# A recommendation tower on one core: unsplit products of four chunks on GpSimd, and a tile's row numbers added one multiplication sooner

## The chip, the cores and the metric

The kernel runs on one core of a Trainium2 chip. The metric is the device time of one execution in microseconds (us). The page and the trace come from one profiled execution; three timed runs stand beside it. Instructions run on five engines: TensorE (PE in the rows, with its weight loads on a row of their own, PEld), VectorE (DVE), ScalarE (ACT), GpSimd (POOL) and SyncE (SP), each in its own program order, with semaphores between them.

## The reference

39 embedding rows of 16 floats are looked up for each of 512 samples. Three layers of a compressed interaction network follow, then a small perceptron on their sums. In the core of it, `x0` has the shape batch x 39 x 16:

```python
for idx, (W, b) in enumerate(params):
    z = jnp.einsum('bhd,bkd,hks->bsd', x0, xk, W) + b[None, :, None]
    z = jax.nn.relu(z)
    if idx != n_layers - 1:
        half = z.shape[1] // 2
        xk = z[:, :half, :]
        direct.append(z[:, half:, :])
    else:
        direct.append(z)
logit = jnp.sum(jnp.concatenate(direct, axis=1), axis=-1)
...
h = jnp.concatenate([z, dense_ctx], axis=1)
h = jnp.maximum(h @ W_top1 + b_top1, 0.0)
h = jnp.maximum(h @ W_top2 + b_top2, 0.0)
y = h @ W_top3
```

A layer therefore multiplies each of 39 rows with each row of `xk` (39 of them in layer 0, by symmetry 780 pairs, and 64 in layers 1 and 2) and contracts the products with 128 columns of weights.

## The kernel before, in words

**Tiles and chunks.** The batch is cut into 16 tiles of 32 samples; with 16 numbers per sample a tile has N = 512 columns. The products of a layer are laid out in chunks of 128 partitions x 512 columns: 7 chunks in layer 0, 20 in layers 1 and 2, of which the last has only 64 rows. `x0_pairs` holds for each chunk the `x0` factor, in five quads of four chunks that SP loads; `xk` comes from the layer before.

**Two kinds of product.** A chunk of kind "p" (plain) is multiplied in full by POOL (`multiply`, L318 to L323) from `xk_sb`, and PE takes it as ordinary fp32 (L632). A group of kind "s" (split) has two chunks: DVE multiplies it into PSUM from `xk_ps` (L544), ACT rounds it into `prod_hi` (L431), DVE forms the remainder `prod_lo` (L553), and PE adds four products of `prod_hi` (L641) and then two of `prod_lo` (L646). PE waits for `hi_ready` ahead of the four and for `lo_ready` ahead of the two.

**Order within a layer.** `GROUPS` (L63 to L67) lists the groups of each layer by kind, first chunk and number of chunks; PE's `contract` walks that list, and POOL and DVE each take their own kind in the same sequence. Layers 1 and 2 begin with a split group and go on with a plain pair. POOL's products go through a ring of `PLAIN_RING` places; POOL waits on `plain_used` for a place.

**Order over layers.** In a tile PE runs layer 1, then layer 0 of the next tile, then layer 2 (`tile`, L664 to L686). ACT empties an accumulator with `evacuate`. At the end of layer 1 it writes `xk_ps` (L445, L446), then `xk_sb` (L447, L448), then `direct01` (L454), and only then comes to the roundings of layer 2's first split groups. DVE's order in layer 2 is: product 0, product 1, remainder 0, product 2, remainder 1, a sum, product 3 and so on, since `split` in PSUM has two places (L605 to L610).

**Gathers.** POOL also issues the gathers of embedding rows: for tile t + 3 during tile t, ten of them (L313), after a small addition that forms the row numbers (`number_rows`, L302 to L308). `GATHERS_AFTER` says which gathers follow which multiplication. Gathered rows are stored to `x0_scratch` by SP and loaded back as `x0_pairs` and `x0_other`.

**First and last tile.** In tile 0 the last four gathers for tile 2 and all of tile 3's lie between POOL's products. In tile 15 there is no layer 0; PE runs the first matmuls of the perceptron in its place.

Of the kernel before, what the change touches and what calls it, by code (L numbers as in the profile page):

```python
# [29 lines left out]
P = 128  # L30
BATCH, FIELDS, DIM = 512, 39, 16
# [20 lines left out]
GJ = 10  # L52
# [23 lines left out]
PL = [len(of_kind("p", layer)) for layer in range(3)]  # L76
S_TILE, P_TILE = sum(S), sum(PL)
SPLIT_RING = 4
PSUM_RING = 2
PLAIN_RING = 5  # L80
assert P_TILE % PLAIN_RING == 0


# [4 lines left out]
assert GROUPS[2][-1][0] == "s"  # L88
assert CHUNKS0 <= EARLY_QUADS * QUAD

GATHERS_AFTER = [(0, 1), (1, 2), (2, 3), (3, 4), (4, 9), (9, 9), (9, 9), (9, GJ), (GJ, GJ), (GJ, GJ)]

FIRST_GATHERS = GJ - PL[1]
FIRST_GATHERS_AFTER = [(0, 0)] * PL[1] + [(0, 8), (8, 8), (8, 9), (9, 9), (9, GJ), (GJ, GJ)]
assert len(GATHERS_AFTER) == len(FIRST_GATHERS_AFTER) == P_TILE
H1, H2 = 512, 256
EARLY = 2

# [1 line left out]
def build(nc, tables, ids, w0, w0_mirror, w1, w2, cin_bias, dense, wt1, bt1, wt2, bt2,  # L100
# [5 lines left out]
    with ExitStack() as ctx:  # L106
        def sb(name, shape, dt=F32):
            return ctx.enter_context(nc.sbuf_tensor(name, shape, dt))
# [9 lines left out]
        x0_other = sb("x0_other", [P, 2, N])  # L118
        xk_sb = sb("xk_sb", [P, 2, N])
        direct01 = sb("direct01", [P, N])  # L120
        direct2 = sb("direct2", [P, N])
        plain = sb("plain", [P, PLAIN_RING, WIDE, N])
        prod_hi = sb("prod_hi", [P, SPLIT_RING, WIDE, N], F32R)
        prod_lo = sb("prod_lo", [P, SPLIT_RING, WIDE, N], F32R)

# [2 lines left out]
                staging[:, CHUNKS0 + CHUNKS:CHUNKS0 + 2 * CHUNKS, :]]  # L128
        w0m_sb = staging[:, CHUNKS0 + 2 * CHUNKS:2 * CHUNKS0 + 2 * CHUNKS, :]

        w_plain = [sb(f"w{i}_plain", [P, PL[i], WIDE, LAYER]) for i in range(3)]

        w_hi = [sb(f"w{i}_hi", [P, S[i], WIDE, LAYER], F32R) for i in range(3)]
        w_lo = [sb(f"w{i}_lo", [P, S[i], WIDE, LAYER], F32R) for i in range(3)]
# [15 lines left out]
        split = ctx.enter_context(nc.psum_tensor("split", [P, PSUM_RING, WIDE, N], F32))  # L150


        h1 = plain[:, 0:2].rearrange("p a b n -> p (a b) n")
        h2 = plain[:, 2]
        idle = TILES % 2
        acc_h1 = [acc[idle][:, :], xk_ps[idle][:, :], split[:, 0, 0, :], split[:, 0, 1, :]]
        acc_h2 = [split[:, 1, 0, :], split[:, 1, 1, :]]
        acc_y = xk_ps[1 - idle][0:1, :]
# [27 lines left out]
        y_ready, y_copied, y_stored = sem("y_ready"), sem("y_copied"), sem("y_stored")  # L186
# [114 lines left out]
        def _(pool):  # L301
            def number_rows(t, odd):  # L302

                pool.tensor_tensor(rows_now[:, odd, :],
                                   ids_sb[:, t + 1, :] if isinstance(t, int) else
                                   ids_sb[:, bass.ds(t + 1, 1), :].rearrange("p o j -> p (o j)"),
                                   ids_sb[:, 0, :], ALU.add).then_inc(row_numbers, 1)
                pool.wait_ge(row_numbers, 1)  # L308

            def gather(odd, j):  # L310

                parts = P if j < GJ_FULL else REST_GP
                pool.indirect_dma_start(  # L313
                    gathered[0:parts, odd, j * DIM:(j + 1) * DIM], None, tables,
                    bass.IndirectOffsetOnAxis(ap=rows_now[0:parts, odd, j:j + 1], axis=0)
                ).then_inc(rows_in[odd], 16)

            def multiply(layer, i, g, parity):  # L318

                c, k = of_kind("p", layer)[i]  # L320
                xk = x0_other if layer == 0 else xk_sb
                nc.gpsimd.tensor_tensor(plain[:, plain_buffer(g), 0:k, :], x0_pairs[:, parity, c:c + k, :],  # L322
                                        over_chunks(xk[:, parity, :], k), ALU.mult).then_inc(plain_ready, 1)  # L323

            def gather_tile(t, rows=GJ):
                number_rows(t, t % 2)
                pool.sem_clear(row_numbers)
                for j in range(rows):
                    gather(t % 2, j)

# [11 lines left out]
            def tile(t, parity, half):  # L342


                p = at(pool, t, P_TILE, PL[0])
                quads = at(pool, half, QUAD_INC, QUAD_INC)
                next_quads = at(pool, half, QUAD_INC, QUAD_INC * (1 + parity))
                next_other = at(pool, half, OTHER_INC, OTHER_INC * (1 + parity))
                ahead, odd = 3, 1 - parity
                first = isinstance(t, int) and t == 0  # L350
                gathers = not (isinstance(t, int) and t + ahead >= TILES)

                stored = at(pool, half, STORED_INC, STORED_INC * (1 + parity))
                steps = [(1, i) for i in range(PL[1])]
                if not is_last(t):
                    steps += [(0, i) for i in range(PL[0])]
                steps += [(2, i) for i in range(PL[2])]
                for n, (layer, i) in enumerate(steps):
                    if layer and not i:
                        pool.wait_ge(xk_in_sbuf[layer], t + 1)  # L360
                    if layer == 1:
                        pool.wait_ge(quad_in[parity][of_kind("p", 1)[i][0] // QUAD], quads)
                    if layer == 0 and not i:
                        pool.wait_ge(other_in[1 - parity], next_other)
                    if layer == 0:
                        pool.wait_ge(quad_in[1 - parity][of_kind("p", 0)[i][0] // QUAD], next_quads)

                    if not (isinstance(p, int) and p + n < PLAIN_RING):
                        pool.wait_ge(plain_used, p + (n + 1 - PLAIN_RING))
                    multiply(layer, i, n, parity if layer else 1 - parity)  # L370
                    if first and n < PL[1]:
                        gather(0, FIRST_GATHERS + n)
                    for j in range(*(FIRST_GATHERS_AFTER if first else GATHERS_AFTER)[n]) if gathers else ():
                        if not j:
                            pool.wait_ge(x0_stored[odd], stored)
                            number_rows(at(pool, t, 1, ahead), odd)
                            pool.sem_clear(row_numbers)
                        gather(odd, j)

            tile(0, 0, 0)  # L380
# [8 lines left out]
        def _(act):  # L389
# [120 lines left out]
                act.wait_ge(h2_ready, m + 1)  # L510
                nc.scalar.activation(h2[:, m, :], acc_h2[m], ACT.Relu, bias=bt2_sb[:, m:m + 1]).then_inc(h2_relu, 1)
            act.wait_ge(y_ready, 1)
            nc.scalar.copy(y_sb[:, :], acc_y).then_inc(y_copied, 1)
            act.wait_ge(y_copied, 1)
            act.dma_start(y, y_sb[:, :]).then_inc(y_stored, 16)
            act.wait_ge(y_stored, 16)

        @block.vector
# [248 lines left out]
```

## Time and profile before

| what | value |
|---|---|
| median of the three runs | 656.38 us (654.56, 656.47, 656.38) |
| profiled execution, its own time | 654.86 us |
| its span, first to last instruction | 653.0 us |
| PE busy | 609.8 us, 93% of the span |
| DVE busy | 553.4 us, 85% |
| POOL busy | 518.8 us, 79% |
| ACT busy | 348.8 us, 53% |
| mean granted TensorE clock | 0.995 |

The busy shares are averages over a start of some 33 us without matmuls, sixteen tiles and an end. In the rows a time is counted from the first instruction. A matmul's start is recorded while the one before still streams, and its end is modelled, so the distance from one start to the next tells what one costs. A row "x4" merges four like instructions: its first number is the start of the first, its second the time to the end of the last.

### The profile page before, as it was taken

To read this page: it belongs to the slowest core of one execution; us is meant where nothing else is said; L and a number is where in the kernel's file an instruction comes from. 1 tells how busy PE (TensorE), PEld (TensorE's weight loads), DVE (VectorE), ACT (ScalarE), POOL (GpSimd) and SP (SyncE) were. 2 spreads that over 40 slices of the span, in tenths; PEclk is the share of its full clock that TensorE was granted. 3 is DMA by queue.
4 is the path that set the end of the run, shared out by engine and by line. 5 is a ranking of instruction groups with operands and counts; after the bars stand their busy time and mean duration, and the time that the engine had idled before them with its cause. 6 is when DMAs were issued, how large, how long until landed. Compare 5 with 4: busy or idle time off the path is not lost.

```text
span 653.0 us, 7604 instructions
## 1 busy us (share of the span) xinstructions
PE 609.8 (93%) x2004; PEld 371.4 (57%) x2004; DVE 553.4 (85%) x498; ACT 348.8 (53%) x442; POOL 518.8 (79%) x340
## 2 busy tenths in 40 slices
PE   0069899999999999999999999999999999999998
PEld 0046556565656656565656666565656656665553
DVE  1379969999999999999999999999999999999450
ACT  2445636455554747455555747465655647465322
POOL 5678999989899998989899898989898956648150
PEclk9989999999999999999999999999999999999999
DMA  9588191735527190725537190826546280802000
GB/s 221 177 271 305 31 323 21 264 102 170 196 99 265 25 337 4 280 85 182 183 128 236 43 321 3 299 66 203 162 144 221 66 295 0 323 15 70 0 1 0
DMA packets 75053, 100.19 MB, mean 153 GB/s; under 512 B 16065, under 2 KB 30529, under 8 KB 75042
## 3 DMA queue, kind: packets, MB, share of 16 engines
q1 hardware_dynamic: 65248, 94.18, 42.2%
q10 hardware_dynamic: 4674, 4.60, 2.7%
q0 software_dynamic: 5120, 1.29, 1.8%
q8 instruction: 4, 0.07, 0.0%
q14 instruction: 7, 0.06, 0.0%
HBM read 94.04 MB, written 6.00 MB: 153 GB/s over the span
## 4 chain that ended last, share of the span: by engine, by line
PE 87%; POOL 8%; issue 2%; DMA 2%; SPq 1%; ACT 0%; POOLq 0%
PE acc L632 39%; PE acc L641 30%; PE acc L646 15%; POOL gathered L313 5%; POOL plain L322 3%; PE split L701 1%; DMA gathered<-tables,rows_now 1%; DMA x_scratch<-gathered 1%; PE split L656 1%; DMA ids_sb<-ids 0%; PE acc L656 0%; SPq L249 0%; PE xk_ps L656 0%; PE split L652 0%; PE xk_ps L706 0%
## 5 line engine op out<-in xcount | busy, mean ns | idle before, releaser
L322 POOL TENSOR_TENSOR plain<-x_pairs,xk_sb 128x1024 f32<-128x1024 f32 x144 | 341.1, 2393 | 56.1 <-ACT xk_sb L436 55.1
L431 ACT CAST prod_hi<-split 128x1024 fp32r<-128x1024 f32 x224 | 223.8, 1014 | 200.0 <-DVE split L544 196.7
L544 DVE TENSOR_TENSOR split<-x_pairs,xk_ps 128x1024 f32<-128x1024 f32 x224 | 273.4, 1228 | 33.4 <-ACT xk_ps L436 7.6
L632 PE MATMUL acc<-plain,w_plain 128*128 128x512 f32 (+1 forms) x608 | 292.2, 600 | 3.3 <-POOL plain L322 3.3
L553 DVE TENSOR_TENSOR prod_lo<-split,prod_hi 128x1024 fp32r<-128x1024 f32 x224 | 272.4, 1220 | 24.8 <-ACT prod_hi L431 24.8
L641 PE MATMUL acc<-prod_hi,w_lo 128*128 128x512 f32 x448 | 226.2, 505 | 37.7 <-ACT prod_hi L431 37.7
L313 POOL DMA_INDIRECT gathered<-tables,rows_now x160 | 154.3, 964 | 47.1 <-issue 32.7
L641 PE MATMUL acc<-prod_hi,w_hi 128*128 128x512 f32 x448 | 177.0, 395 | 0.0
L632 PEld LDWEIGHTS acc<-plain,w_plain 128*128 128x128 f32 (+1 forms) x608 | 112.4, 189 | 102.2 <-issue 85.4
L641 PEld LDWEIGHTS acc<-prod_hi,w_lo 128*128 128x128 f32 x448 | 85.0, 190 | 102.6 <-issue 88.4
L646 PE MATMUL acc<-prod_lo,w_hi 128*128 128x512 f32 x448 | 141.0, 396 | 0.0
L641 PEld LDWEIGHTS acc<-prod_hi,w_hi 128*128 128x128 f32 x448 | 85.1, 190 | 40.3 <-issue 27.0
L646 PEld LDWEIGHTS acc<-prod_lo,w_hi 128*128 128x128 f32 x448 | 83.4, 189 | 22.1 <-DVE prod_lo L553 3.8
L436 ACT ACTIVATE direct<-acc,bias 64x512 f32<-64x512 f32 (+1 forms) x48 | 32.9, 685 | 55.4 <-PE acc L646 54.6
L436 ACT ACTIVATE xk_sb<-acc,bias 64x512 f32<-64x512 f32 x64 | 43.6, 681 | 4.0 <-PE acc L646 3.2
L436 ACT ACTIVATE xk_ps<-acc,bias 64x512 f32<-64x512 f32 x32 | 20.8, 650 | 14.7 <-PE acc L646 14.5
L560 DVE TENSOR_REDUCE logits<-direct 128x512 f32 (+1 forms) x32 | 21.6, 676 | 7.5 <-ACT direct L436 7.5
L322 POOL TENSOR_TENSOR plain<-x_pairs,x_other 128x512 f32<-128x512 f32 x16 | 20.7, 1293 | 3.7 <-DMA x_pairs<-x_scratch 3.4
L535 DVE TENSOR_TENSOR w_lo<-x_pairs,w_hi 128x256 fp32r<-128x256 f32 x14 | 5.0, 420 | 10.2 <-ACT w_hi L412 10.2
L464 ACT COPY xk_ps<-x_other 128x512 f32<-128x512 f32 x16 | 9.5, 595 | 5.0 <-DMA x_other<-x_scratch 5.0
L451 ACT COPY xk_ps<-xk_sb 128x512 f32<-128x512 f32 x16 | 9.4, 590 | 0.5
L701 PE MATMUL split<-plain,wt_sb 128*128 128x512 f32 x16 | 7.0, 592 | 0.0
(31 smaller groups left out, 43.0 us busy)
## 6 DMA issues: line engine op xcount, KB each, us to landing
x_pairs<-x_scratch SPq DMA_DIRECT2D x80, 1024.0 KB, 7.0
x_scratch<-gathered SPq DMA_DIRECT2D x64, 72.0 KB
gathered<-tables,rows_now POOLq DMA_INDIRECT x160
x_other<-x_scratch SPq DMA_DIRECT2D x32, 80.0 KB
x_other<-x_scratch SPq DMA_DIRECT2D x16, 96.0 KB
x_scratch<-gathered SPq DMA_DIRECT2D x64, 6.0 KB
wt_sb<-wt ACTq DMA_DIRECT2D x2, 512.0 KB, 4.5
x_scratch<-gathered SPq DMA_DIRECT2D x16, 54.0 KB
```

The lines of the kernel that those rows point to most:

```text
L313: pool.indirect_dma_start(gathered[0:parts, odd, j * DIM:(j + 1) * DIM], None, tables, bass.IndirectOffsetOnAxis(ap=rows_now[0:parts, odd, ...
L322: nc.gpsimd.tensor_tensor(plain[:, plain_buffer(g), 0:k, :], x0_pairs[:, parity, c:c + k, :], over_chunks(xk[:, parity, :], k), ALU.mult). ...
L431: nc.scalar.copy(prod_hi[:, buf, 0:k, :], split[:, psum_buffer(g), 0:k, :]).then_inc(hi_ready, 1)
L436: return nc.scalar.activation(out, acc_in, ACT.Relu, bias=bias[rows, layer:layer + 1])
L464: nc.scalar.copy(xk_ps[parity][:, :], x0_other[:, parity, :]).then_inc(xk_in_psum[0], 1)
L544: nc.vector.tensor_tensor(split[:, psum_buffer(g), 0:k, :], x0_pairs[:, parity, c:c + k, :], over_chunks(xk_ps[parity][:, :], k), ALU.mult ...
L553: nc.vector.tensor_tensor(prod_lo[:, buf, 0:k, :], split[:, psum_buffer(g), 0:k, :], prod_hi[:, buf, 0:k, :].bitcast(F32), ALU.subtract).t ...
L560: nc.vector.tensor_reduce(logits[:, which, columns], direct[:, :].rearrange("p (b d) -> p b d", d=DIM), AX.X, ALU.add).then_inc(free, 1)
L632: last = nc.tensor.matmul(out, w_plain[layer][0:rows, g, j, :], plain[0:rows, slot, j, :], start=start, stop=False)
L641: nc.tensor.matmul(out, w[layer][:, g, j, :], prod_hi[:, buf, j, :], start=start, stop=False)
L646: last = nc.tensor.matmul(out, w_hi[layer][:, g, j, :], prod_lo[:, buf, j, :], start=False, stop=(n == len(GROUPS[layer]) - 1 and j == k - 1))
L701: last = nc.tensor.matmul(acc_h2[m], wt2_sb[:, c, m * P:(m + 1) * P], h1[:, c, :], start=(c == 0), stop=(c == H1 // P - 1))
```

## The change

`GROUPS` of layers 1 and 2 now holds plain groups of four chunks, with one pair left over in layer 2, and every layer begins with two split groups. The number of plain and split chunks in each layer stays as it was (8 and 12 in layer 1, 10 and 10 in layer 2), and so do the four, two and one matmuls that each of them costs. The ring of plain places has three places of four chunks instead of five of two. A tile has six POOL multiplications instead of ten, so the lists of gathers are rewritten to go with them. `number_rows` no longer waits for its own result; it is issued ahead of a multiplication and its result is waited for behind that multiplication, just ahead of the gathers. The perceptron's `h1` and `h2` take other places of the ring, and `y_sb` lies in `x0_other`, which makes room for the larger ring.

```diff
-          [("s", 0, 2), ("p", 2, 2), ("s", 4, 2), ("p", 6, 2), ("s", 8, 2), ("s", 10, 2),
-           ("p", 12, 2), ("s", 14, 2), ("p", 18, 2), ("s", 16, 2)],
-          [("s", 0, 2), ("p", 2, 2), ("s", 4, 2), ("p", 6, 2), ("s", 8, 2), ("p", 10, 2),
-           ("s", 12, 2), ("p", 14, 2), ("p", 18, 2), ("s", 16, 2)]]
+          [("s", 0, 2), ("s", 2, 2), ("p", 4, 4), ("s", 8, 2), ("s", 10, 2), ("p", 16, 4), ("s", 12, 2), ("s", 14, 2)],
+          [("s", 0, 2), ("s", 2, 2), ("p", 4, 4), ("s", 8, 2), ("p", 16, 4), ("s", 10, 2), ("p", 14, 2), ("s", 12, 2)]]
+PLAIN_WIDE = 4
...
-PLAIN_RING = 5
+PLAIN_RING = 3
...
-GATHERS_AFTER = [(0, 1), (1, 2), (2, 3), (3, 4), (4, 9), (9, 9), (9, 9), (9, GJ), (GJ, GJ), (GJ, GJ)]
-
-FIRST_GATHERS = GJ - PL[1]
-FIRST_GATHERS_AFTER = [(0, 0)] * PL[1] + [(0, 8), (8, 8), (8, 9), (9, 9), (9, GJ), (GJ, GJ)]
+GATHERS_AFTER = [(0, 2), (2, 4), (4, 9), (9, 10), (GJ, GJ), (GJ, GJ)]
+
+FIRST_GATHERS = 6
+FIRST_GATHERS_AFTER = [(0, 0), (0, 0), (0, 8), (8, 9), (9, GJ), (GJ, GJ)]
+
+REST_GATHERS_AFTER = [(FIRST_GATHERS, FIRST_GATHERS + 2), (FIRST_GATHERS + 2, GJ)]
...
-        plain = sb("plain", [P, PLAIN_RING, WIDE, N])
+        plain = sb("plain", [P, PLAIN_RING, PLAIN_WIDE, N])
...
+
+            def rows_are_numbered():
                 pool.wait_ge(row_numbers, 1)
+                pool.sem_clear(row_numbers)
...
+                    after = (FIRST_GATHERS_AFTER if first else GATHERS_AFTER)[n] if gathers else (0, 0)
+                    begins = after[0] == 0 and after[1] > 0
+                    if begins:
+                        pool.wait_ge(x0_stored[odd], stored)
+                        number_rows(at(pool, t, 1, ahead), odd)
                     multiply(layer, i, n, parity if layer else 1 - parity)
                     if first and n < PL[1]:
-                        gather(0, FIRST_GATHERS + n)
-                    for j in range(*(FIRST_GATHERS_AFTER if first else GATHERS_AFTER)[n]) if gathers else ():
-                        if not j:
-                            pool.wait_ge(x0_stored[odd], stored)
-                            number_rows(at(pool, t, 1, ahead), odd)
-                            pool.sem_clear(row_numbers)
+                        for j in range(*REST_GATHERS_AFTER[n]):
+                            gather(0, j)
+                    if begins:
+                        rows_are_numbered()
+                    for j in range(*after):
                         gather(odd, j)
```

**The start of layer 2 on PE.** In the loop over tiles, from the first product of layer 2's first split group on. `acc1` is the accumulator, `w2_lo`, `w2_hi` and `w2_plain` are layer 2's weights, and the brackets name the semaphore that the row waits for. Before:

```order
L641 MATMUL acc1<-prod_hi,w2_lo 128x512 [waits hi_ready]
L641 MATMUL acc1<-prod_hi,w2_hi 128x512
L641 MATMUL acc1<-prod_hi,w2_lo 128x512
L641 MATMUL acc1<-prod_hi,w2_hi 128x512
L646 MATMUL acc1<-prod_lo,w2_hi 128x512 [waits lo_ready]
L646 MATMUL acc1<-prod_lo,w2_hi 128x512
L629 REGISTER_ALU
L632 MATMUL acc1<-plain,w2_plain 128x512 [waits plain_ready]
L632 MATMUL acc1<-plain,w2_plain 128x512
```

And in the changed kernel, whose rows count eight lines more, from the second split group on, which there follows the first at once:

```order
L654 MATMUL acc1<-prod_lo,w2_hi 128x512 [waits lo_ready]
L654 MATMUL acc1<-prod_lo,w2_hi 128x512
L646 REGISTER_ALU
L649 MATMUL acc1<-prod_hi,w2_lo 128x512 [waits hi_ready]
L649 MATMUL acc1<-prod_hi,w2_hi 128x512
L649 MATMUL acc1<-prod_hi,w2_lo 128x512
L649 MATMUL acc1<-prod_hi,w2_hi 128x512
L654 MATMUL acc1<-prod_lo,w2_hi 128x512 [waits lo_ready]
L654 MATMUL acc1<-prod_lo,w2_hi 128x512
L637 REGISTER_ALU
L640 MATMUL acc1<-plain,w2_plain 128x512 [waits plain_ready]
L640 MATMUL acc1<-plain,w2_plain 128x512 x3
```

The plain pair that lay between the first and the second split group has moved behind the second, and has become four chunks. A row of a plain product here stands for two matmuls in the trace.

**Layer 2 on POOL.** In the loop over tiles, from the wait for layer 2's `xk_sb` on; the row of L313 or L317 is the tile's last gather. Before:

```order
L369 REGISTER_ALU [waits xk2_in_sbuf]
L322 TENSOR_TENSOR plain<-x0_pairs,xk_sb 128x1024 [waits plain_used]
L369 REGISTER_ALU
L322 TENSOR_TENSOR plain<-x0_pairs,xk_sb 128x1024 [waits plain_used]
L369 REGISTER_ALU
L322 TENSOR_TENSOR plain<-x0_pairs,xk_sb 128x1024 [waits plain_used]
L313 DMA gathered<-tables,rows_now 96x16
```

And now:

```order
L373 REGISTER_ALU [waits xk2_in_sbuf]
L326 TENSOR_TENSOR plain<-x0_pairs,xk_sb 128x2048 [waits plain_used]
L317 DMA gathered<-tables,rows_now 96x16
L373 REGISTER_ALU
L326 TENSOR_TENSOR plain<-x0_pairs,xk_sb 128x2048 [waits plain_used]
L373 REGISTER_ALU
L326 TENSOR_TENSOR plain<-x0_pairs,xk_sb 128x1024 [waits plain_used]
```

The last gather now follows the first multiplication of layer 2 instead of the third, and two multiplications in a tile's layer 2 are 2048 columns wide.

## Rows read from the trace of the kernel before

**Rows 1.** The page's first part: engine, busy us, share of the span, instructions.

```profile
PE 609.8 (93%) x2004; PEld 371.4 (57%) x2004; DVE 553.4 (85%) x498; ACT 348.8 (53%) x442; POOL 518.8 (79%) x340
```

**Rows 2.** The chain that ended last, by engine.

```profile
PE 87%; POOL 8%; issue 2%; DMA 2%; SPq 1%; ACT 0%; POOLq 0%
```

**Rows 3.** The waits of the whole span: total us, times, longest.

```profile
PE acc L641 <- ACT prod_hi L431: 37.7, 2, 33.2
PEld acc L646 <- DVE prod_lo L553: 3.8, 16, 0.2
PE acc L632 <- POOL plain L322: 3.3, 2, 2.9
POOL plain L322 <- ACT xk_sb L436: 55.1, 14, 15.4
```

**Rows 4.** Windows: busy us (records) of PE, PEld, DVE, ACT, POOL; granted clock; DMA.

```profile
44.30:49.70 5.40, 5.35 (x11) 3.25 (x11) 5.19 (x5) 2.43 (x3) 5.06 (x4) 0.50 0.67 220
306.50:343.05 36.55, 36.55 (x123) 22.58 (x123) 34.24 (x31) 20.87 (x25) 32.49 (x22) 1.00 0.49 162
```

**Rows 5.** Timeline of ACT from the end of tile 7's layer 1.

```profile
322.31 1.31 ACT L436 ACTIVATE xk_ps<-acc,bias 64x512 f32<-64x512 f32 x2 [0.47 <-PE acc L646]
323.55 1.37 ACT L436 ACTIVATE xk_sb<-acc,bias 64x512 f32<-64x512 f32 x2
325.65 1.93 ACT L431 CAST prod_hi<-split 128x1024 fp32r<-128x1024 f32 x2
```

**Rows 6.** Timeline of DVE in the same stretch.

```profile
323.65 2.36 DVE L544 TENSOR_TENSOR split<-x_pairs,xk_ps 128x1024 f32<-128x1024 f32 x2
326.70 1.23 DVE L553 TENSOR_TENSOR prod_lo<-split,prod_hi 128x1024 fp32r<-128x1024 f32 x1 [0.69 <-ACT prod_hi L431]
329.10 1.22 DVE L553 TENSOR_TENSOR prod_lo<-split,prod_hi 128x1024 fp32r<-128x1024 f32 x1
```

**Rows 7.** Timeline of PE and PEld at the start of tile 7's layer 2.

```profile
327.08 0.39 PE L641 MATMUL acc<-prod_hi,w_lo 128*128 128x512 f32 x1
327.31 0.40 PE L641 MATMUL acc<-prod_hi,w_hi 128*128 128x512 f32 x1
327.98 0.30 PEld L646 LDWEIGHTS acc<-prod_lo,w_hi 128*128 128x128 f32 x2 [0.24 <-DVE prod_lo L553]
328.55 1.88 PE L632 MATMUL acc<-plain,w_plain 128*128 128x512 f32 x4
```

**Rows 8.** The page's groups of POOL's products, and POOL's timeline in tile 7's layer 2.

```profile
L322 POOL TENSOR_TENSOR plain<-x_pairs,xk_sb 128x1024 f32<-128x1024 f32 x144 | 341.1, 2393 | 56.1 <-ACT xk_sb L436 55.1
L322 POOL TENSOR_TENSOR plain<-x_pairs,x_other 128x512 f32<-128x512 f32 x16 | 20.7, 1293 | 3.7 <-DMA x_pairs<-x_scratch 3.4
...
325.08 7.09 POOL L322 TENSOR_TENSOR plain<-x_pairs,xk_sb 128x1024 f32<-128x1024 f32 x3 [1.17 <-ACT xk_sb L436]
332.31 0.94 POOL L313 DMA_INDIRECT gathered<-tables,rows_now  x1
333.27 7.07 POOL L322 TENSOR_TENSOR plain<-x_pairs,xk_sb 128x1024 f32<-128x1024 f32 x3
```

**Rows 9.** Timeline of POOL and PE in tile 0.

```profile
59.95 1.00 POOL L313 DMA_INDIRECT gathered<-tables,rows_now  x1 [0.79 <-POOL rows_now L304]
61.26 0.94 POOL L313 DMA_INDIRECT gathered<-tables,rows_now  x1 [0.31 <-issue]
69.71 4.67 POOL L322 TENSOR_TENSOR plain<-x_pairs,xk_sb 128x1024 f32<-128x1024 f32 x2
72.12 1.99 PE L632 MATMUL acc<-plain,w_plain 128*128 128x512 f32 x4 [2.91 <-POOL plain L322]
83.80 2.18 PE L632 MATMUL acc<-plain,w_plain 128*128 128x512 f32 x4 [0.39 <-POOL plain L322]
```

**Rows 10.** Timeline of PE and DVE in tile 15's layer 2.

```profile
621.01 1.45 PE L632 MATMUL acc<-plain,w_plain 128*128 128x512 f32 x3
621.28 1.22 DVE L553 TENSOR_TENSOR prod_lo<-split,prod_hi 128x1024 fp32r<-128x1024 f32 x1
```

More of the change, by code:

```diff
@@ L89 @@
 assert CHUNKS0 <= EARLY_QUADS * QUAD
-GATHERS_AFTER = [(0, 1), (1, 2), (2, 3), (3, 4), (4, 9), (9, 9), (9, 9), (9, GJ), (GJ, GJ), (GJ, GJ)]
-FIRST_GATHERS = GJ - PL[1]
-FIRST_GATHERS_AFTER = [(0, 0)] * PL[1] + [(0, 8), (8, 8), (8, 9), (9, 9), (9, GJ), (GJ, GJ)]
-assert len(GATHERS_AFTER) == len(FIRST_GATHERS_AFTER) == P_TILE
+GATHERS_AFTER = [(0, 2), (2, 4), (4, 9), (9, 10), (GJ, GJ), (GJ, GJ)]
+FIRST_GATHERS = 6
+FIRST_GATHERS_AFTER = [(0, 0), (0, 0), (0, 8), (8, 9), (9, GJ), (GJ, GJ)]
+REST_GATHERS_AFTER = [(FIRST_GATHERS, FIRST_GATHERS + 2), (FIRST_GATHERS + 2, GJ)]
+assert len(GATHERS_AFTER) == len(FIRST_GATHERS_AFTER) == P_TILE and len(REST_GATHERS_AFTER) == PL[1]
 H1, H2 = 512, 256
@@ L129, in build @@
         w0m_sb = staging[:, CHUNKS0 + 2 * CHUNKS:2 * CHUNKS0 + 2 * CHUNKS, :]
-        w_plain = [sb(f"w{i}_plain", [P, PL[i], WIDE, LAYER]) for i in range(3)]
+        w_plain = [sb(f"w{i}_plain", [P, PL[i], PLAIN_WIDE, LAYER]) for i in range(3)]
         w_hi = [sb(f"w{i}_hi", [P, S[i], WIDE, LAYER], F32R) for i in range(3)]
@@ L144, in build @@
         bt2_sb = sb("bt2_sb", [P, H2 // P])
-        y_sb = sb("y_sb", [1, BATCH])
+        y_sb = x0_other[0:1, 0, :]
         acc = [ctx.enter_context(nc.psum_tensor(f"acc{i}", [P, N], F32)) for i in range(2)]
@@ L150, in build @@
         split = ctx.enter_context(nc.psum_tensor("split", [P, PSUM_RING, WIDE, N], F32))
-        h1 = plain[:, 0:2].rearrange("p a b n -> p (a b) n")
-        h2 = plain[:, 2]
+        h1 = plain[:, 0]
+        h2 = plain[:, 1, 0:2]
         idle = TILES % 2
@@ L369, in tile @@
                         pool.wait_ge(plain_used, p + (n + 1 - PLAIN_RING))
+                    after = (FIRST_GATHERS_AFTER if first else GATHERS_AFTER)[n] if gathers else (0, 0)
[3 more added lines that the diff above has]
+                        number_rows(at(pool, t, 1, ahead), odd)
                     multiply(layer, i, n, parity if layer else 1 - parity)
                     if first and n < PL[1]:
-                        gather(0, FIRST_GATHERS + n)
-                    for j in range(*(FIRST_GATHERS_AFTER if first else GATHERS_AFTER)[n]) if gathers else ():
-                        if not j:
-                            pool.wait_ge(x0_stored[odd], stored)
-                            number_rows(at(pool, t, 1, ahead), odd)
-                            pool.sem_clear(row_numbers)
+                        for j in range(*REST_GATHERS_AFTER[n]):
+                            gather(0, j)
+                    if begins:
+                        rows_are_numbered()
+                    for j in range(*after):
                         gather(odd, j)
@@ L512, in _ @@
             act.wait_ge(y_ready, 1)
-            nc.scalar.copy(y_sb[:, :], acc_y).then_inc(y_copied, 1)
+            nc.scalar.copy(y_sb, acc_y).then_inc(y_copied, 1)
             act.wait_ge(y_copied, 1)
-            act.dma_start(y, y_sb[:, :]).then_inc(y_stored, 16)
+            act.dma_start(y, y_sb).then_inc(y_stored, 16)
             act.wait_ge(y_stored, 16)
```

## The prediction

> **What bounds the kernel now.** I read the shares first. PE is busy for 93% of the span, DVE for 85%, POOL for 79% [rows 1], which alone would leave three candidates. The chain of waits decides: PE holds 87% of it and POOL 8% [rows 2]. The list of waits says where. PE has one wait of 33.2 us, the empty start, and a handful at the beginning: 37.7 us in two waits for ACT, and 3.3 us for POOL [rows 3]. Behind them stands only a wait of 0.2 us, 16 times, for `lo_ready`: once in each tile. POOL waits 55.1 us for `xk_sb`: it is early, not late. The window of tile 7 confirms it: PE is busy for all of its 36.55 us at full clock, DVE for 34.24, POOL for 32.49 [rows 4]. So the start is a mixed affair, and from tile 1 on PE sets the pace with nothing to spare. A saving on POOL is worth nothing there; any wait of PE costs its full length, once in each tile.
>
> The place to look at is the turn from layer 1 to layer 2, for layer 2's inputs come out of layer 1's sums, and PE has only layer 0 to work on in between. In tile 7 ACT begins `xk_ps` at 322.31, `xk_sb` follows at 323.55, and it comes to the first two roundings of layer 2 at 325.65, done at 327.58 [rows 5]. DVE has made the two products by 326.01, waits 0.69 us for the rounding, writes the first remainder from 326.70 to 327.93, and the second only from 329.10 to 330.32, behind product 2 [rows 6]. PE begins the first split group at 327.08; the weights of its remainder load at 327.98, just behind DVE, and PE goes on to the first plain pair at 328.55 [rows 7]. That pair covers the time until the second remainder.
>
> **The change part by part.**
>
> *PE's work.* The same matmuls in another order, at zero cost: plain and split follow each other without a seam in the rows. Steps between starts give the prices: 0.23 us for a split matmul (327.08 to 327.31), so 1.37 us for a group of six; a row of four plain ones lasts 1.88 us with its modelled tail of 0.59, so 0.43 each and 0.86 a chunk [rows 7]. The pair with the half-height chunk takes 0.30 more (2.18 against 1.88) [rows 7, 9]; it has a like place in the new order.
>
> *The second split group of layer 2, tiles 1 to 14.* It now starts at 328.55, where the plain pair stood. Its four products of `prod_hi` take 4 x 0.23 = 0.92 us: `prod_hi` is there since 327.58. At 329.46 PE wants the second remainder, and DVE ends it at 330.32. From a remainder's end to the matmul that uses it the first group shows 0.15 us: DVE's end at 327.93, the first weight load at 327.98, the second 0.11 later [rows 6, 7]. So PE goes on at 330.47, **1.01 us late**. Nothing on the other engines moves to meet it: the order on ACT and DVE is unchanged, and both start from the end of layer 1, which is PE's own. The chain from there to the second remainder is fixed; PE's cover shrank by the 1.71 us of the pair, of which 0.70 was slack. Queued behind the waiting PE stand all of layer 2 and so the next tile. 14 x 1.01 = **14.1 us**.
>
> *The same place in tile 15.* There PE fills with perceptron matmuls and begins the first pair at 621.01; the second remainder ends at 622.50 [rows 10]. 622.50 + 0.15 - (621.01 + 0.92) = **0.7 us**.
>
> *POOL's wider products.* No row shows 2048 columns. One chunk costs 1293 ns and two 2393 [rows 8], so a chunk adds 1.10 and four would take 4.59 us. Bounds: 4.40 with no fixed share at all, 4.79 for two pairs. I take 4.59, on the line through the two rows. By the Trainium skill (GPSIMD Engine Reference, Performance versus the Vector engine), a tensor_tensor of 2048 fp32 columns takes 4497 ns; with that the sum would be some 0.4 us lower.
>
> Are they in time in layer 2? POOL starts at 325.08, behind `xk_sb` [rows 8]; the first four chunks are there at 329.67, and PE, held up, wants them at 330.93. POOL then issues the last gather: from product to product that costs 1.10 us (332.17 to 333.27). The second four are ready at 325.08 + 4.59 + 1.10 + 4.59 = 335.36; PE wants them at 330.93 + 4 x 0.86 + 1.37 = 335.73. That is in time by 0.37 us, and stays so up to 4.75 us a product. In layer 1 POOL starts right after the tile before, over 4 us ahead (337.8 + 0.2 + 4.59 = 342.5, wanted two groups into layer 1, at 344.1 + 2.7). A place of the ring is free when POOL comes to it, since PE has read layer 2's first four chunks by 334.4 and POOL wants that place again only at about 338. Cost: **0**, with at the upper bound 0.1 us in each of the 12 tiles that gather.
>
> *POOL's saving.* In each tile four fours replace eight pairs, at 0.2 us less for each four, and the earlier addition hides the 0.79 us that POOL waits for it [rows 9]. In the steady tiles this lengthens only POOL's wait for `xk_sb` (1.17 us in tile 7 [rows 8]): **0**. The wait for `x0_stored` now stands ahead of layer 1's first product, with all of POOL queued behind; but SP issues that store a whole tile earlier, so it should find it done.
>
> *The start.* In tile 0 PE did wait for POOL, 2.91 us at 72.12 and 0.39 at 83.80 [rows 9]. POOL begins layer 2's first product at 69.71. Two merged fours save 0.38 us, two gathers in a row cost 1.25 instead of 1.10, twice, which adds 0.30, and of the 0.79 us and the addition behind it some 0.6 go: the new start is 69.03, and the first four chunks are ready only at 73.62. PE has done one group more by then. The second four come at 73.62 + 1.10 + 4.59 = 79.31, and PE ends with them (3.73), a group, a pair and a group at 87.49. Before: 83.80 + 2.01 + 1.37 = 87.18. **+0.3 us**; between -0.5 and +1.1 at the bounds, since four fours lie on this path.
>
> *The end* keeps its length: `h1`, `h2` and `y` only lie elsewhere.
>
> **Sum.** 654.86 + 14.1 + 0.7 + 0.3 = 670.0 us on the profiled execution's own time. The median of the three runs is 1.5 us above that; I go half way and predict **670.7 us**.
>
> **Rivals.**
>
> *Absorbed (not slower).* The wait comes, but PE makes it up, because DVE is the true pace-maker. For it: with its own waits DVE fills nearly all of tile 7, 34.24 busy plus two waits like the 0.69. The Trainium skill says something of this kind: judge TensorE's headroom by the busy share of its weight loads and other engines by occupancy (Perfetto Trace Analysis, Identifying the Most-Contended Engine). By it PE has 43% left and DVE would be the one to watch. Against it: starts on PE follow each other at 0.23 and 0.43 us without a gap for the whole tile, PE being busy for 36.55 of 36.55 us, and DVE's two waits are for ACT, which waits for PE. It would decide if PE could run its later matmuls faster than those steps; then the time is 654.86 + 0.3 plus half of 1.5, 656 us, no change. Faster it would be only if POOL's saving at the start came out near 2 us as well.
>
> *A second wait, for the second four chunks.* If a wide product costs more than 4.75 us, PE waits there too, for twice the excess. At 4.90 us: 2 x 0.15 = 0.3 us in 12 tiles is 3.6, and 4 x 0.31 = 1.2 more at the start: 675.5 us. At 5.1 it would be 681. Against it: both rows are on the low side of two pairs.
>
> *The clock falls.* In the stretch from 44.30 to 49.70 the granted clock was 0.50, the lower of the two levels (1.2 GHz) [rows 4], behind a wait of PE of 4.5 us (37.7 - 33.2 [rows 3]). Those 5.4 us hold a group and a pair, 3.1 us at the steps above: 2.3 us lost. If each tile's wait did that, 15 x 2.3 = 34.5 us would come on top: 705 us. Against it: after the 2.91 us wait at 72.12 the four plain matmuls end in 1.99 us, so the clock was up [rows 9].
>
> *The change does nothing of what it says* is ruled out by the order: POOL's rows are 2048 wide, and the addition stands ahead of the product.
>
> **How the numbers follow.** The forecast has 0.83, the second wait 0.09, the clock 0.02, absorbed 0.05 (no change) and faster 0.01. Lower end: no hand-over beside the remainder's end (0.86 a tile, 12.6 in all) and -0.5 at the start is 667.0. Upper end: +1.1 at the start, 1.2 for the second four chunks, some 0.1 a tile of drift on DVE (its last rounding of layer 0 now waits for a place of `prod_hi` that PE frees about when it comes to it), and all of the 1.5: 654.86 + 14.8 + 1.1 + 1.2 + 1.5 + 1.5 = 675.0; with a little of the second wait 676. Range **666.5 to 676 us**. A measurement of this kernel tells 0.3%, 2 us, from no change. Faster 0.01, the same 0.05, slower 0.94.
>
> **What the profile after would show.** Right: on PEld a wait of about 1.0 to 1.2 us, 15 times, for DVE's remainder at the line of the `prod_lo` matmuls, beside the old 0.2 us; tiles 37.5 to 37.6 us apart instead of 36.5; PE no longer busy throughout; POOL's wide product at 4.5 to 4.7 us and its wait for `xk_sb` near 3 us; PE's waits for POOL in tile 0 alone. Wrong: no such wait; waits for POOL in every tile; PE steps at twice 0.23 us; or a wait of POOL at the head of layer 1.

## The result and the profile after

The changed kernel takes 669.78 us in the median of four runs (669.59 to 670.0) against 655.47 us, the median of four runs of the kernel before: a ratio of 1.0218, 95% interval 1.0195 to 1.024. It is slower by 14.3 us; 670.7 us was forecast. Its profiled execution took 670.0 us, with a span of 668.2 us.

The page's first part and the chain that ended last, as in [rows 1, 2]:

```profile
PE 614.8 (92%) x2004; PEld 371.2 (56%) x2004; DVE 553.2 (83%) x498; ACT 348.5 (52%) x442; POOL 506.5 (76%) x276
PE 70%; ACT 7%; issue 7%; POOL 7%; DVE 6%; DMA 2%; SPq 1%; DVEq 0%; ACTq 0%; POOLq 0%
```

The shares tell almost nothing: one to three points less everywhere, as if every engine had gained room. The chain tells it: PE's part has fallen from 87 to 70%, and ACT and DVE, which had none, hold 13%. A chain through ACT's roundings and DVE's remainders now closes in the tiles. The list of waits names the place, as in [rows 3] (total us, times, longest):

```profile
PEld acc L654 <- DVE prod_lo L561: 22.3, 31, 1.2
PE acc L654 <- DVE prod_lo L561: 11.5, 16, 0.7
POOL plain L326 <- ACT xk_sb L444: 85.4, 15, 16.9
PE acc L640 <- POOL plain L326: 2.1, 2, 1.4
```

The old wait of 0.2 us for `lo_ready` is still there, and beside it stands one of 1.2 us in each tile. PE's own row has it at 0.7 us, since the matmul before still streams while the weights wait. POOL's waiting for `xk_sb` has grown by 30 us and bought nothing.

In tile 7, DVE first, then the weight loads (PEld), then PE, all at the start of layer 2, as in [rows 6, 7]:

```profile
331.88 1.23 DVE L561 TENSOR_TENSOR prod_lo<-split,prod_hi 128x1024 fp32r<-128x1024 f32 x1 [0.57 <-ACT prod_hi L439]
333.13 1.23 DVE L552 TENSOR_TENSOR split<-x_pairs,xk_ps 128x1024 f32<-128x1024 f32 x1
334.27 1.22 DVE L561 TENSOR_TENSOR prod_lo<-split,prod_hi 128x1024 fp32r<-128x1024 f32 x1
...
333.15 0.30 PEld L654 LDWEIGHTS acc<-prod_lo,w_hi 128*128 128x128 f32 x2 [0.24 <-DVE prod_lo L561]
335.55 0.30 PEld L654 LDWEIGHTS acc<-prod_lo,w_hi 128*128 128x128 f32 x2 [1.16 <-DVE prod_lo L561]
...
334.43 0.40 PE L649 MATMUL acc<-prod_hi,w_hi 128*128 128x512 f32 x1
335.55 0.73 PE L654 MATMUL acc<-prod_lo,w_hi 128*128 128x512 f32 x2 [0.72 <-DVE prod_lo L561]
336.11 3.59 PE L640 MATMUL acc<-plain,w_plain 128*128 128x512 f32 x8
```

The second remainder ends at 335.49 and PE's load follows at 335.55. The first matmul after it is recorded 1.12 us behind the one before, where the usual step is 0.23; and its pair takes 0.73 us instead of 0.62, so 0.11 more. 1.12 - 0.23 + 0.11 = 1.00 us are lost. The next tile has the same wait at 373.01, so tiles lie 37.46 us apart. One such period in the windows, with the columns of [rows 4]:

```profile
335.55:373.01 37.46, 36.72 (x122) 22.48 (x123) 34.18 (x31) 20.87 (x26) 31.65 (x18) 1.00 0.48 159
```

PE has one hole of 0.74 us, the wait that opens the next tile's second remainder; the clock is full, and DVE, ACT and POOL have no more work than before.

Where the 15.1 us between the two profiled executions lie is read off two kinds of marks: ACT's reading of a tile's layer-2 sums, once in each tile, and the end of the span.

| stretch | before | after | difference |
|---|---|---|---|
| start and tile 0, to the reading of its sums | 87.61 | 87.27 | -0.34 |
| 14 tiles, mean from reading to reading | 36.52 | 37.46 | 14 x 0.936 = +13.1 |
| tile 15 | 36.79 | 37.45 | +0.66 |
| from the last reading to the end | 17.30 | 19.00 | +1.7 |

### The profile page after: what moved, and what is told of

Same layout as the page of the kernel before. It is cut to its first block, busy times and chain, and to the rows that moved or that the text cites. A ratio compares the mean times of both kernels' runs of the same rounds, so it can differ in the third digit from the quotient of the medians.

```text
span 668.2 us, 7431 instructions
## 1 busy us (share of the span) xinstructions
PE 614.8 (92%) x2004; PEld 371.2 (56%) x2004; DVE 553.2 (83%) x498; ACT 348.5 (52%) x442; POOL 506.5 (76%) x276
## 4 chain that ended last, share of the span: by engine, by line
PE 70%; ACT 7%; issue 7%; POOL 7%; DVE 6%; DMA 2%; SPq 1%; DVEq 0%; ACTq 0%; POOLq 0%
PE acc L640 36%; PE acc L649 20%; PE acc L654 11%; DVE prod_lo L561 6%; POOL gathered L317 4%; ACT xk_sb L444 3%; ACT prod_hi L439 2%; POOL plain L326 2%; ACT xk_ps L444 2%; PE split L709 1%; DMA gathered<-tables,rows_now 1%; PE split L664 1%; DMA x_scratch<-gathered 1%; DMA x_pairs<-x_scratch 1%; ACT direct L444 0%
## 5 line engine op out<-in xcount | busy, mean ns | idle before, releaser
L326 POOL TENSOR_TENSOR plain<-x_pairs,xk_sb 128x2048 f32<-128x2048 f32 (+1 forms) x80 | 330.3, 4145 | 85.9 <-ACT xk_sb L444 85.4
L640 PE MATMUL acc<-plain,w_plain 128*128 128x512 f32 (+1 forms) x608 | 282.8, 597 | 2.1 <-POOL plain L326 2.1
L649 PE MATMUL acc<-prod_hi,w_lo 128*128 128x512 f32 x448 | 207.1, 462 | 37.6 <-ACT prod_hi L439 37.6
L317 POOL DMA_INDIRECT gathered<-tables,rows_now x160 | 153.3, 958 | 42.6 <-issue 38.6
L654 PE MATMUL acc<-prod_lo,w_hi 128*128 128x512 f32 x448 | 142.9, 400 | 11.5 <-DVE prod_lo L561 11.5
```

What stands on the lines that cost most here:

```text
L317: pool.indirect_dma_start(gathered[0:parts, odd, j * DIM:(j + 1) * DIM], None, tables, bass.IndirectOffsetOnAxis(ap=rows_now[0:parts, odd, ...
L640: last = nc.tensor.matmul(out, w_plain[layer][0:rows, g, j, :], plain[0:rows, slot, j, :], start=start, stop=False)
L649: nc.tensor.matmul(out, w[layer][:, g, j, :], prod_hi[:, buf, j, :], start=start, stop=False)
L654: last = nc.tensor.matmul(out, w_hi[layer][:, g, j, :], prod_lo[:, buf, j, :], start=False, stop=(n == len(GROUPS[layer]) - 1 and j == k - 1))
```

## The experiments

"Tiles" below means the mean distance of these readings in tiles 1 to 14, from the run's profiled execution: 36.52 us in the kernel before, 37.46 in the changed one. It is free of what happens at the start and the end.

**1. The kernel before once more.** No edit, one execution.

> The kernel before, unchanged, for a second profile of its end. In the changed kernel's profile four perceptron matmuls at the very end follow each other at 0.85 us instead of 0.43, which costs 1.7 us; in the profile of before they do not. If that comes and goes from execution to execution, this profile may show it too, in some place near the end, and times of one kernel differ by up to 2 us; if the change causes it, the end takes 17.3 us from the last reading of layer 2's sums, as in the first profile of before. Tiles 36.5 us apart either way.

Measured: 659.6 us, with tiles 36.53 us apart, as before. All of its excess lies outside these distances: the first tile's sums are read at 88.92 us instead of 87.61, and 20.68 us lie between the last reading and the end instead of 17.30. The last section comes back to both.

**2. The order alone.** The kernel before with two entries of layer 2's list exchanged; pairs, ring and row numbers stay.

```diff
-          [("s", 0, 2), ("p", 2, 2), ("s", 4, 2), ("p", 6, 2), ("s", 8, 2), ("p", 10, 2),
+          [("s", 0, 2), ("s", 4, 2), ("p", 2, 2), ("p", 6, 2), ("s", 8, 2), ("p", 10, 2),
```

> The kernel before with one edit: in layer 2 the second split group stands ahead of the first plain pair. All products stay two chunks wide, the ring keeps five places. Theory (order alone): PE wants the second remainder 1.01 us before DVE has it, in each tile; tiles 37.4 to 37.5 us apart instead of 36.5, in all some 669 to 670 us. Rival (the width of the products or the ring of three places makes the kernel slower): tiles stay 36.5 us apart and the time 655 us. Rival (the wait is only half of it): a value in between.

Measured: 669.61 us (668.56 to 670.75), ratio 1.022, interval 1.0183 to 1.0256; tiles 37.54. PEld's rows at the start of tile 7's layer 2:

```profile
332.82 0.30 PEld L646 LDWEIGHTS acc<-prod_lo,w_hi 128*128 128x128 f32 x2 [0.24 <-DVE prod_lo L553]
335.21 0.30 PEld L646 LDWEIGHTS acc<-prod_lo,w_hi 128*128 128x128 f32 x2 [1.16 <-DVE prod_lo L553]
```

The same two waits, to a hundredth. One exchanged pair, without a single wide product, gives the whole loss.

**3. Four plain chunks as the cover.** The changed kernel with the four between the two split groups.

```diff
-          [("s", 0, 2), ("s", 2, 2), ("p", 4, 4), ("s", 8, 2), ("p", 16, 4), ("s", 10, 2), ("p", 14, 2), ("s", 12, 2)]]
+          [("s", 0, 2), ("p", 4, 4), ("s", 2, 2), ("s", 8, 2), ("p", 16, 4), ("s", 10, 2), ("p", 14, 2), ("s", 12, 2)]]
```

> The changed kernel with one edit: in layer 2 the first four plain chunks stand ahead of the second split group again. Theory: the wait for the second remainder goes, but POOL needs 4.58 us behind xk_sb for the four, against 2.40 for a pair, so PE waits for POOL instead: POOL starts 3.0 us after layer 1's end, so the four are there 7.6 us after it, and PE wants them 6.45 us after it: 1.1 to 1.2 us in each tile, tiles 37.5 to 37.7 us apart, in all 670 to 673 us. Rival (the order of the split groups is all): tiles 36.5 us apart, in all 655 to 657 us.

Measured: 676.46 us in the median (673.0 to 678.07), ratio 1.0327, interval 1.029 to 1.0363; tiles 37.70 in the profiled execution, which took 673.0 us. PE in tile 7:

```profile
337.64 3.70 PE L640 MATMUL acc<-plain,w_plain 128*128 128x512 f32 x8 [1.04 <-POOL plain L326]
```

The remainder's wait is gone, but PE now waits for POOL: four chunks come 4.6 us behind `xk_sb`, a pair 2.39. The cover has to be small enough to be ready itself. The median is above what was expected, the tiles are not: the three executions without a profile show a mean clock of 0.990 instead of 0.995. They left no trace, so where in them it fell is not known.

**4. A pair as the cover, the rest in fours.** The changed kernel with the pair in that place and its last gather one multiplication later.

```diff
-          [("s", 0, 2), ("s", 2, 2), ("p", 4, 4), ("s", 8, 2), ("p", 16, 4), ("s", 10, 2), ("p", 14, 2), ("s", 12, 2)]]
+          [("s", 0, 2), ("p", 2, 2), ("s", 4, 2), ("p", 6, 4), ("s", 10, 2), ("s", 12, 2), ("p", 16, 4), ("s", 14, 2)]]
...
-GATHERS_AFTER = [(0, 2), (2, 4), (4, 9), (9, 10), (GJ, GJ), (GJ, GJ)]
+GATHERS_AFTER = [(0, 2), (2, 4), (4, 9), (9, 9), (9, GJ), (GJ, GJ)]
```

> The changed kernel with layer 2 as split, a pair, split, four, split, split, four, split, and the last gather behind the four. Theory: the pair covers the second remainder again, so that wait goes; the first four are ready some 7 us behind xk_sb (2.39 + 4.58), when PE has wanted them for about 0.45 us, and the second four are in time: tiles 36.9 to 37.0 us apart, in all 662 to 664 us. Rival (wide products cost a full microsecond in each tile wherever they stand): tiles 37.4 to 37.5 us apart. Rival (the order of the first three groups is all): 36.5 us apart, 656 us.

Measured: 663.72 us (662.15 to 665.42), ratio 1.0092, interval 1.0062 to 1.0123; tiles 36.92. PE in tile 7:

```profile
333.30 1.88 PE L640 MATMUL acc<-plain,w_plain 128*128 128x512 f32 x4
...
336.82 3.70 PE L640 MATMUL acc<-plain,w_plain 128*128 128x512 f32 x8 [0.24 <-POOL plain L326]
```

The pair covers the remainder as it did before. What is left of the loss in the tiles is a wait for the first four chunks behind the pair, 0.39 us a tile. The rest of this execution's excess lies in tile 0, 2.4 us (sums read at 90.0 us instead of 87.61), and at the end, 1.7 us; the last section shows that such pieces come without a change too.

**5. ACT's order.** The changed kernel; ACT rounds layer 2's first product ahead of reading `direct01`, so that the chain to the remainders starts earlier.

```diff
-            def evacuate(layer, t, parity, used):
+            def evacuate(layer, t, parity, used, between=None):
...
+                if between:
+                    between()
                 relu(direct01[direct, :], z[direct, :], layer, direct).then_inc(acc_read[layer], 1)
...
-                evacuate(1, t, parity, s + S[1])
+                evacuate(1, t, parity, s + S[1], lambda: round_group(2, 0, s, g, parity))
                 for i in range(S[2]):
-                    round_group(2, i, s, g + i, parity)
+                    if i:
+                        round_group(2, i, s, g + i, parity)
```

> The changed kernel with one edit on ACT: at the end of layer 1 it rounds layer 2's first product before it writes direct01, not after. Theory (the wait is the end of a chain from layer 1's end over ACT and DVE to the second remainder): the chain gets shorter by the 0.5 to 0.6 us that DVE waited for that rounding, so PE's wait falls from 1.01 to about 0.45 us and tiles are 36.9 us apart, in all 661 to 663 us; PE may now wait up to 0.1 us for direct01 ahead of layer 2. Rival (DVE's own work sets the pace, and PE's wait only shows it): tiles stay 37.4 to 37.5 us apart and the time 669.8 us.

Measured: 663.85 us (663.07 to 666.61), ratio 1.0134, interval 1.0092 to 1.0177, above the 661 to 663 us expected. Tiles 1 to 12 take 37.23 us, tiles 13 and 14, which gather nothing, 36.82. PE in tile 7:

```profile
334.22 0.73 PE L657 MATMUL acc<-prod_lo,w_hi 128*128 128x512 f32 x2 [0.20 <-DVE prod_lo L564]
...
339.91 3.90 PE L643 MATMUL acc<-plain,w_plain 128*128 128x512 f32 x8 [0.15 <-POOL plain L326]
```

The wait for the remainder shrinks from 0.72 to 0.20 us: the chain from layer 1's end does set it. But PE, no longer held up there, comes sooner to the second four chunks, and the margin of 0.37 us that the prediction had for them is used up.

**6. The gather out of POOL's way.** The kernel of experiment 5 with the last gather ahead of layer 2's products, in POOL's idle time.

```diff
-GATHERS_AFTER = [(0, 2), (2, 4), (4, 9), (9, 10), (GJ, GJ), (GJ, GJ)]
+GATHERS_AFTER = [(0, 2), (2, 4), (4, GJ), (GJ, GJ), (GJ, GJ), (GJ, GJ)]
```

> The run before this one (ScalarE rounds layer 2's first product ahead of the direct rows) took 37.23 us a tile in the tiles that gather for the next one and 36.82 us in tiles 13 and 14, which gather nothing. This kernel differs from it only in the place of the last gathers: they are issued ahead of layer 2's products, in POOL's idle time before xk_sb. Theory: the 0.41 us is PE's wait for POOL's second product of four, and a gather of about 1.1 us between POOL's two products of four makes it. Then tiles 1 to 12 fall to about 36.8 to 36.9 us, the wait of PE for POOL in layer 2 goes, and the time is 658 to 661 us. Rival: the 0.41 us comes from something else in the gathering tiles (the transfers themselves, or ScalarE and VectorE work on gathered rows). Then tiles 1 to 12 stay at 37.2 us and the time at 663 to 665 us.

Measured: 661.31 us (659.66 to 663.56), ratio 1.0077, interval 1.0056 to 1.0098. Tiles 1 to 12 fall to 36.83 us, the same as 13 and 14. POOL in tile 7:

```profile
324.65 0.92 POOL L317 DMA_INDIRECT gathered<-tables,rows_now  x1 [0.30 <-issue]
328.19 11.48 POOL L326 TENSOR_TENSOR plain<-x_pairs,xk_sb 128x2048 f32<-128x2048 f32 x3 [2.62 <-ACT xk_sb L444]
```

And the one entry of PE waiting for POOL in the list of waits:

```profile
PE acc L643 <- POOL plain L326: 1.4, 1, 1.4
```

One wait for POOL is left, in tile 0. So the 0.41 us was the gather on POOL's path. The median lies 0.3 us above the range given. The profiled execution, 662.17 us, has a longer tile 0 (sums read at 88.95 us) and an end of 19.0 us; whether the others had them is not known.

**7. The chain made longer.** The changed kernel with one more reading of 384 columns on ACT, into a tile that nobody reads, between `xk_sb` and `direct01`.

```diff
+        unused = sb("unused", [P, 384])
...
+                if layer:
+                    relu(unused[direct, :], z[direct, 0:384], layer, direct)
                 relu(direct01[direct, :], z[direct, :], layer, direct).then_inc(acc_read[layer], 1)
```

> The changed kernel with one more ACT instruction at the end of layer 1, between xk_sb and direct01: a relu of 64x384 into a tile that nobody reads, some 0.55 us. Theory (chain over ACT and DVE): every later step of the chain is 0.55 us later, PE's waits in layer 2 add up to 1.6 us instead of 1.1, tiles 38.0 us apart, in all 677 to 679 us. Rival (ACT is half idle, so the instruction is hidden): tiles 37.46 us apart, 670 us.

Measured: 677.5 us (675.91 to 678.04), ratio 1.03, interval 1.0262 to 1.0338; tiles 37.91, which is 0.45 more. ACT and PEld in tile 7:

```profile
333.68 0.58 ACT L445 ACTIVATE unused<-acc,bias 64x384 f32<-64x384 f32 x1
334.16 0.67 ACT L445 ACTIVATE direct<-acc,bias 64x512 f32<-64x512 f32 x1
...
335.93 0.19 PEld L652 LDWEIGHTS acc<-prod_hi,w_lo 128*128 128x128 f32 x1 [0.38 <-ACT prod_hi L440]
337.19 0.30 PEld L657 LDWEIGHTS acc<-prod_lo,w_hi 128*128 128x128 f32 x2 [0.50 <-DVE prod_lo L564]
339.57 0.30 PEld L657 LDWEIGHTS acc<-prod_lo,w_hi 128*128 128x128 f32 x2 [1.16 <-DVE prod_lo L564]
```

The instruction costs a step of 0.48 us on ACT (333.68 to 334.16), and 0.45 of it come out in every tile. The longest wait has not grown: the whole chain is late, and PE already stops at the first rounding and the first remainder. The expected 0.55 was too much, because the step is shorter than the instruction's 0.58.

**8. Row numbers alone.** The kernel before with the changed `number_rows`, and nothing else of the change:

```diff
...
+                    if begins:
+                        pool.wait_ge(x0_stored[odd], stored)
+                        number_rows(at(pool, t, 1, ahead), odd)
                     multiply(layer, i, n, parity if layer else 1 - parity)
...
+                    if begins:
+                        rows_are_numbered()
```

> The kernel before with only the row numbers' part of the change: they are added ahead of a multiplication and waited for behind it. Theory: worth some 0.7 to 0.8 us at the start, where PE waits for POOL in tile 0, and nothing in the steady tiles, where only POOL's wait for xk_sb grows; 0.3 to 1 us in all, tiles 36.5 us apart. Rival (POOL's savings count in each tile): 0.8 us a tile, some 12 us in all, 643 us.

Measured: 655.9 us over 12 runs (654.17 to 658.44) against 656.85 over 20, ratio 0.9974, interval 0.9954 to 0.9994; tiles 36.53. PE's wait for POOL at the start has fallen from 3.3 to 1.9 us:

```profile
PE acc L638 <- POOL plain L325: 1.9, 2, 1.5
```

This part of the change is a small gain, and nothing in a tile: the ratio's interval ends just below 1, and tile 0's sums are read at 87.34 us instead of 87.61.

**9. What beats both.** The kernel before with its order and its pairs, the early row numbers, ACT's order of experiment 5, and in tile 0 the gathers spread over layer 2's products:

```diff
-FIRST_GATHERS_AFTER = [(0, 0)] * PL[1] + [(0, 8), (8, 8), (8, 9), (9, 9), (9, GJ), (GJ, GJ)]
+FIRST_GATHERS_AFTER = [(0, 0)] * PL[1] + [(0, 5), (5, 5), (5, 6), (6, 7), (7, 8), (8, GJ)]
```

> The kernel before with its groups of two, the row numbers added one multiplication sooner, ACT rounding layer 2's first product before it writes direct01, and in tile 0 five gathers instead of eight behind layer 0's product, the other five spread over layer 2's products. Theory: the start gains 0.7 us from the row numbers and 1.5 to 2 us from the gathers, since PE waits 3.3 us for POOL there; each tile gains the 0.08 us wait for the first remainder, 1.2 us in all: 651 to 653 us, about 0.995 of before, tiles 36.44 us apart. Rival (other waits take the place at the start): 654 to 656 us.

Measured: 653.68 us over seven runs (653.33 to 656.34) against 656.85 us, ratio 0.9937, interval 0.9912 to 0.9962, just above the 651 to 653 us expected. Steady tiles take 36.45 us; the old wait of 0.24 us for the remainder is gone. In the profiled execution, at 656.34 us the slowest of the seven, tile 0's sums are read at 87.12 us, tile 1 takes 37.73 us and the end 18.99. Some of the gain is lost again in tiles 0 and 1, where PE now waits for POOL three times:

```profile
83.35 2.18 PE L641 MATMUL acc<-plain,w_plain 128*128 128x512 f32 x4 [0.97 <-POOL plain L325]
91.88 1.98 PE L641 MATMUL acc<-plain,w_plain 128*128 128x512 f32 x4 [0.21 <-POOL plain L325]
110.01 1.98 PE L641 MATMUL acc<-plain,w_plain 128*128 128x512 f32 x4 [0.44 <-POOL plain L325]
```

Experiment 8 has the row numbers by themselves. ACT's order and the spread gathers were not tried apart, though of the three only ACT's order changes what a steady tile waits for.

## Why the prediction held, and where it didn't

**The bound.** PE sets the pace from tile 1 on: confirmed from both sides. A wait of 1.00 us on PE comes with 0.94 in every tile, and 0.48 us more on the chain ahead of it costs 0.45 (experiment 7). With the chain shortened instead, the tiles that gather nothing take 0.64 us less (experiment 5). POOL's saving, 12.3 us of busy time, moved nothing in the steady tiles.

**The second remainder, tiles 1 to 14.** Forecast 1.01 us a tile and 14.1 us in all; the wait measures 1.00, but the tiles lie only 0.936 further apart, 13.1 us in all. The sum was off by 1.0 us in the term for PE's work: the prediction took the same matmuls in another order for equal, since "plain and split follow each other without a seam in the rows". There is a small seam. From a split group's second matmul to whatever follows the group, the steady tiles of the changed kernel take 1.156 us in the mean behind a plain product and 1.136 behind another split group, groups with a wait left out; in the kernel before it is 1.157 and 1.139. Nine split groups of a tile stood behind a plain product, and six do now, which makes some 0.06 of the 0.07 us a tile that come back outside the wait. Experiment 2, with eight of them, takes 37.54. No run changed the seams alone.

**Tile 15.** Forecast 0.7 us, measured 0.66.

**POOL's wider product.** Forecast 4.59 us on the line through one and two chunks; its 64 products take 4.54 to 4.64, with a median of 4.58. The figure of the Trainium skill for an addition of 2048 fp32 columns (GPSIMD Engine Reference, Performance versus the Vector engine), 4497 ns, is 2% below that median. POOL in tile 7, as in [rows 8]:

```profile
330.25 4.62 POOL L326 TENSOR_TENSOR plain<-x_pairs,xk_sb 128x2048 f32<-128x2048 f32 x1 [3.34 <-ACT xk_sb L444]
335.02 0.94 POOL L317 DMA_INDIRECT gathered<-tables,rows_now  x1
335.96 6.92 POOL L326 TENSOR_TENSOR plain<-x_pairs,xk_sb 128x2048 f32<-128x2048 f32 x2
```

The second four chunks were in time, and the margin was as thin as the prediction had it: experiment 5 removed a part of PE's own wait and ran into it at once, and experiment 6 showed the gather between the two products to be what fills it.

**The start.** Forecast +0.3 us, measured -0.34. PE in tile 0, as in [rows 9]:

```profile
70.77 0.73 PE L654 MATMUL acc<-prod_lo,w_hi 128*128 128x512 f32 x2 [0.72 <-DVE prod_lo L561]
72.92 3.70 PE L640 MATMUL acc<-plain,w_plain 128*128 128x512 f32 x8 [1.41 <-POOL plain L326]
78.65 3.90 PE L640 MATMUL acc<-plain,w_plain 128*128 128x512 f32 x8 [0.65 <-POOL plain L326]
```

PE's two waits for POOL are there, 1.41 and 0.65 us. But tile 1's gathers, which come ahead of every product and in the same order in both kernels, ended at 30.05 us in this execution and at 30.63 in the one before. Counted from there, tile 0's sums come after 57.22 instead of 56.98 us, +0.24. That agrees with the term, but does not show it. In experiment 1, with nothing changed, POOL begins layer 2's first product of tile 0 39.45 us after those gathers instead of 39.08, and the sums come after 58.40: two executions of one kernel differ here by more than the term. The new wait for the remainder stands in tile 0 too, so PE has it 16 times and not 15; it costs nothing there, since PE waits for POOL behind it.

**The end.** Forecast 0, measured +1.7 us. The profile after contradicts this step, but the change need not be the cause: the last section shows 0, 1.7 and 3.4 us at this place, the first and the last of them in two executions of the kernel before. That the sum for the profiled execution (670.0 us) was met to the tenth is therefore luck: -1.0 in the tiles and -0.6 at the start against +1.7 at the end. On the medians, which don't rest on one such end, the difference is 14.3 us, and 13.1 + 0.66 = 13.8 of it are seen in the tiles.

**The rivals.** *Absorbed*: no. DVE had its two waits and 83% of the span busy, and PE's wait came out in the tile but for the 0.07 us above. The Trainium skill's rule that judges TensorE's headroom by its weight loads (Perfetto Trace Analysis, Identifying the Most-Contended Engine) would have seen 44% left here; the trace disagrees with it for this kernel, for a wait of 1.00 us cost 0.94. *A second wait*: not in the change, but real, in experiments 4 and 5. *The clock falls*: not in the steady tiles, whose window above shows 1.00 and whose readings all lie 37.44 to 37.47 us apart; the price of 2.3 us a time was near what such a fall costs elsewhere in these runs, 1.7 us.

## What to carry to other kernels

Where one engine is busy throughout and has a wait of nearly nothing in each tile, that wait marks a chain of other engines that is just covered. Work put between the start of that chain and its end is not neutral, though it is the same work in any order: add up what covers the chain before moving it, and compare it with the slack (how much sooner the chain ends than its result is wanted), here 1.71 us of cover against 0.70 of slack. A longer instruction on the idle engine saves that engine's time and delays its first result, so the first product after a turn should stay short; the long ones belong behind it, and only where they are in time themselves (experiment 4 still lost 0.39 us a tile to one). And an engine's idle stretch ahead of its input is the place for its unrelated work, such as a gather, rather than between two products that somebody waits for.

## What was not expected of the hardware

The granted clock drops for a short stretch at the end of an execution in some runs and not in others, whatever the kernel. Windows over the same eight records of the perceptron's matmuls and over the sixteen behind them (columns as in [rows 4]; the counts take in records that reach over an edge), in the kernel before:

```profile
638.45:641.97 3.52, 3.52 (x11) 1.61 (x10) 0.00 (x0) 1.77 (x3) 0.00 (x0) 1.00 0.00 0
641.97:648.93 6.96, 6.96 (x18) 2.85 (x16) 0.00 (x0) 1.37 (x2) 0.00 (x0) 1.00 0.00 0
```

In the changed kernel:

```profile
651.97:657.08 5.11, 5.11 (x10) 2.26 (x11) 0.00 (x0) 1.66 (x3) 0.00 (x0) 0.69 0.00 0
657.08:664.04 6.96, 6.96 (x18) 2.85 (x17) 0.00 (x0) 1.37 (x2) 0.00 (x0) 1.00 0.00 0
```

And in the kernel before once more, experiment 1:

```profile
640.26:646.70 6.44, 6.44 (x9) 2.69 (x10) 0.00 (x0) 1.49 (x3) 0.00 (x0) 0.54 0.00 0
646.70:653.66 6.96, 6.96 (x17) 2.85 (x16) 0.00 (x0) 1.37 (x2) 0.00 (x0) 1.00 0.00 0
```

The same matmuls take 3.52, 5.11 and 6.44 us at a mean clock of 1.00, 0.69 and 0.54, a mixture of 2.4 and 1.2 GHz; the sixteen behind them are at full clock each time. Just ahead of them PE runs eight matmul records of 32 columns, in all three. From the last reading to the end that makes 17.3, 19.0 and 20.7 us. What decides between them is open; no run here changed that place.

The same step shows in tile 0, behind PE's wait for POOL. In the changed kernel the eight records behind a wait of 1.41 us take 3.70 us (shown above). In experiment 6 they take 5.37 behind a wait of 1.35, at a mean granted clock of 0.68 from 73.82 to 79.05:

```profile
73.82 5.37 PE L643 MATMUL acc<-plain,w_plain 128*128 128x512 f32 x8 [1.35 <-POOL plain L326]
```

The kernel before shows it both ways, four records behind a longer wait each time: 1.99 us behind a wait of 2.91 [rows 9], and in experiment 1, at a mean granted clock of 0.55 from 72.39 to 75.87:

```profile
72.39 3.49 PE L632 MATMUL acc<-plain,w_plain 128*128 128x512 f32 x4 [2.13 <-POOL plain L322]
```

So the length of the wait alone does not decide it. The drop accounts for the later first tile of experiment 6 (88.95 - 87.27 = 1.68 us) and has the size of that of experiment 1 (3.49 - 1.99 = 1.50 against 88.92 - 87.61 = 1.31 us). It is a reason to compare kernels by their tiles as well as by their ends.
